# Splitting a 160-channel projection at 128, with the 32 remaining channels of four batches in four column tiles

**Profile.** One profiled execution on the slowest core, in us unless ns is written; L12 is line 12 of the kernel. 1 busy time (PEld: TensorE's weight loads), 2 busy tenths in 40 slices (PEclk: granted clock), 3 DMA queues, 4 the chain that ended last, 5 costly groups with the idle time before them and its releaser, 6 DMA issues.

```text
span 445.6 us, 14010 instructions
## 1 busy us (share of the span) xinstructions
PE 406.6 (91%) x5326; PEld 258.2 (58%) x5326; DVE 300.7 (67%) x888; ACT 219.7 (49%) x524; POOL 176.4 (40%) x480
## 2 busy tenths in 40 slices
PE   8897998999899998999999999977999899898896
PEld 4343555555455665565555556655767666676664
DVE  2415776788578777877786786766756676656653
ACT  2342444545455454555445544555656656555561
POOL 0003216545556745665455657663212242110000
PEclk9598798999999999999999999999999999999999
DMA  8674213515105024042050230414251533425143
GB/s 203 107 150 78 57 29 90 142 37 139 26 18 108 20 59 82 1 89 52 12 125 7 62 78 3 93 46 92 56 111 51 108 79 61 104 65 108 35 120 89
DMA packets 36557, 33.34 MB, mean 75 GB/s; under 512 B 6184, under 2 KB 34700, under 8 KB 36492
## 3 DMA queue, kind: packets, MB, share of 16 engines
q1 hardware_dynamic: 35948, 31.40, 31.2%
q10 hardware_dynamic: 544, 1.05, 1.3%
HBM read 5.56 MB, written 2.62 MB: 18 GB/s over the span
## 4 chain that ended last, share of the span: by engine, by line
PE 50%; DVE 24%; SPq 8%; DMA 7%; issue 5%; ACT 2%; POOL 2%; DVEq 0%; POOLq 0%
PE ps L535 20%; DVE mx L1054 10%; PE ps L694 7%; DVE wt L1023 6%; PE ps L650 5%; SPq L504 4%; DMA ca<-in_ctxT 4%; PE ps L622 3%; PE ps L803 3%; DMA qs<-mt 2%; PE ps L609 2%; PE ps L733 2%; SPq L518 2%; PE ps L753 2%; DVE ipraw L1053 2%
## 5 line engine op out<-in xcount | busy, mean ns | idle before, releaser
L934 ACT ACTIVATE pt<-ps 128x512 f32<-128x512 f32 x160 | 91.8, 596 | 51.8 <-PE ps L650 48.7
L1054 DVE TENSOR_REDUCE mx<-ps 128x8 f32<-128x480 f32 (+3 forms) x192 | 107.0, 579 | 3.8 <-PE ps L622 3.6
L694 PE MATMUL ps<-pt,gram 64*32 64x256 f32 x1280 | 86.4, 386 | 1.2 <-DVE vb L1108 0.8
L700 PE MATMUL ps<-pt,vb 64*32 64x256 f32 x640 | 85.2, 388 | 0.0
L669 PE MATMUL ps<-wt,cst 64*32 64x256 f32 x640 | 83.4, 382 | 0.0
L622 PE MATMUL ps<-ks,qs 96*128 96x128 bf16 x640 | 57.4, 222 | 4.7 <-DMA qs<-xp 2.4
L1023 DVE TENSOR_TENSOR wt<-ps,pt 128x512 f32<-128x512 f32 x80 | 54.7, 684 | 9.6 <-PE ps L694 9.6
L650 PE MATMUL ps<-qs,ks 101*128 101x256 bf16 x320 | 55.5, 278 | 4.5 <-DMA qs<-mt 3.9
L622 PEld LDWEIGHTS ps<-ks,qs 96*128 96x128 bf16 x640 | 42.0, 98 | 23.2 <-issue 10.5
L535 PE MATMUL ps<-zt,wo 80*80 80x256 f32 (+2 forms) x200 | 49.8, 373 | 0.6 <-DVE x L1130 0.6
L1008 DVE TENSOR_TENSOR qr<-ps,qp 128x256 f32<-128x256 f32 x32 | 13.6, 424 | 53.7 <-ACT qp L901 53.7
(11 more groups left out here) (113 smaller groups left out, 696.6 us busy)
## 6 DMA issues: line engine op xcount, KB each, us to landing
qs<-qp SPq DMA_DIRECT2D x96, 128.0 KB, 3.5
ks<-kp SPq DMA_DIRECT2D x96, 80.0 KB, 2.7
qs<-xp SPq DMA_DIRECT2D x96, 32.0 KB, 3.2
x<-in_xT SPq DMA_DIRECT2D x8, 320.0 KB, 5.3
out_T<-x SPq DMA_DIRECT2D x15, 160.0 KB, 2.5
ca<-in_ctxT ACTq DMA_DIRECT2D x2, 512.0 KB, 8.3
qs<-mt SPq DMA_DIRECT2D x32, 20.0 KB
wk<-in_WK SPq DMA_DIRECT2D x2, 160.0 KB, 3.8
```

Of the source, the lines that this page charges most:

```text
L694: last = nc.tensor.matmul(ps[T * hh + 32 * m:T * hh + 32 * m + 32, bank, sub * S:(sub + 1) * S], gram[keys_of(hh), r, 32 * m:32 * m + 32], ...
L700: nc.tensor.matmul(region(pair, hh), vb[0][keys_of(hh), r, v0 + VW_COLS * sub:v0 + VW_COLS * (sub + 1)], pt[keys_of(hh), r, pair, :], star ...
L934: nc.scalar.activation(pt[:, g % 2, 2 * c:2 * c + 2, :].rearrange("p a b -> p (a b)"), ps[:, 2 + (g + c) % 2, :], ACT.Exp, scale=SCALE).th ...
L1054: nc.vector.tensor_reduce(mx[:, tile, p0:p0 + np_, :], o[:, :, :, 0:nt], AX_X, ALU.max).then_inc(red_done, 1)
```

**Timings so far.**

| | us |
|---|---|
| median of three runs (447.96 to 457.8) | 457.57 |
| the profiled execution | 447.41 |
| its span, first to last instruction | 445.6 |
| TensorE busy in it | 406.6 |
| VectorE busy | 300.7 |
| ScalarE busy | 219.7 |
| GpSimd busy | 176.4 |

**Task.**

```python
q = heads(hidden_states @ W_q)                       # layer 0
scores_t = jnp.einsum('bhsd,bhtd->bhst', q, k_t) * attn_scale
probs_t = jax.nn.softmax(scores_t, axis=-1)
text_out = jnp.einsum('bhst,bhtd->bhsd', probs_t, v_t)
qsem = _l2norm(jnp.einsum('bhst,bte->bhse', probs_t, text_ehs))
sem = jnp.einsum('bhse,bne->bhsn', qsem, _l2norm(ip_ehs))
probs_ip = jax.nn.softmax(attn_scores + SEM_SCALE * sem, axis=-1) * spatial_mask
out = (text_out + probs_ip @ v_ip) @ W_out + b_out + residual
...
out = softmax(q @ k.T * sm_scale) @ v                # layer 1, all 64 keys
out = out @ Wo.T + bo + residual
```

**Patch.**

- `x` lies as 128 channels by 4096 tokens (`x`), and the other 32 channels as `x4`: 4 groups of 32 partitions, one batch of four in each, by 1024 tokens.
- The query weights are `wqm` (128 channels) and `wqp`, zeros but for the 32 rows of the batch's group, one copy for each of the four. `q` is one matmul over `x` and one over `x4`. `qx` has one matmul of 512 columns and two of 256 for a pair.
- `y` makes the first 128 output channels with two matmuls, and `ysb` is one operation. The last 32 are made by a new step, `yr`, once in four batches: four column tiles, two matmuls each, and one VectorE operation, `ysr`. For this `zt` and `wz` have five buffers.
- `x` is loaded and stored in more transfers: two for the main part, one for `x4` of four batches. Stores of layer 1 go out by pairs of batches. The query weights are loaded in three transfers, one of which repeats 32 rows four times.
- The copies that order layer 1's query weights go to ScalarE; there are ten of them, for each layer.
- All orders and banks are new. On SP the load of `x` for the second pair stands behind the first `kd` and `qd`. `q(3)` stands behind `mt(0)`; `sc.0(0)` before `q(2)`; `ql(3)` and `xl(2)` behind `neg(1)`; `st.2` and `st.3` before `rd.1` and `rd.2`; in layer 1 `zt` behind `st.4`, and `q`, `pv.1`, `pv.2` between `mt` and `y`. Three store groups of layer 1 stand among its `kd`.

```diff
 FILL_BANK = (
-    {("q", 0): 0, ("qx", 0): 0, ("sc", 0): 1, ("sc", 1): 0, ("sc", 2): 1, ("sc", 3): 0, ("sc", 4): 1,
-     ("ot", 0): 1, ("ot", 1): 0, ("zt", 0): 1, ("y", 0): 1, ("vk", 0): 0, ("vw", 0): 0, ("mt", 0): 1},
...
+    {("q", 0): 0, ("qx", 0): 1, ("yr", 0): 1, ("sc", 0): 1, ("sc", 1): 0, ("sc", 2): 1, ("sc", 3): 0,
+     ("sc", 4): 1, ("ot", 0): 1, ("ot", 1): 0, ("zt", 0): 1, ("y", 0): 1, ("vk", 0): 0, ("vw", 0): 0, ("mt", 0): 1},
...
-        x = sb("x", [HC, 2, ROWS])
+        x = sb("x", [X_MAIN, ROWS])
+        x4 = sb("x4", [128, ROWS // 4])
...
-        zt = sb("zt", [128, 2, S])
+        zt = sb("zt", [128, NZ, 2, S])
...
+            def load_main(pair):
+                rows = slice(2 * S * pair, 2 * S * pair + 2 * S)
+                sp.dma_start(x[0:HC, rows], xT[:, 0, rows]).then_inc(x_in[pair], 16)
+                sp.dma_start(x[HC:, rows], xT[0:H1, 1, rows]).then_inc(x_in[pair], 16)
+
+            def load_rest(n):
+                rows = xT[H1:, 1, 4 * S * n:4 * S * n + 4 * S].rearrange("c (i t) -> i c t", i=4)
+                sp.dma_start(x4[:, S * n:S * n + S], rows).then_inc(x4_in[n], 16)
+
+            def load_wq(n):
+                sp.dma_start(wq[0:HC, :], WQ[n, :, 0]).then_inc(wq_in, 16)
+                sp.dma_start(wq[HC:, :], WQ[n, 0:H1, 1]).then_inc(wq_in, 16)
+                sp.dma_start(wqr[:, :], WQ[n, H1:, 1].unsqueeze(0).broadcast_to([4, 32, C])).then_inc(wq_in, 16)
...
+            def store_rest(g, _):
+                n = (g - B) // 4
+                sp.wait_ge(yr_sb, g // 4 + 1)
+                rows = outT[H1:, 1, 4 * S * n:4 * S * n + 4 * S].rearrange("c (i t) -> i c t", i=4)
+                sp.dma_start(rows, x4[:, S * n:S * n + S]).then_inc(out_done, 16)
...
-                accumulate(ps[:, bank, 0:S], [(wqc[lay][:, h, 0:MAIN * R], x[:, h, rows]) for h in range(2)], q_ps)
+                steps = [(wqm[:, main], x[:, b * S:b * S + S]), rest_step(b, main, None)[1:]]
+                accumulate(ps[:, bank, 0:S], steps, q_ps)
...
+                tiles = [pair_steps(pair, slice(MAIN * R, C)) for pair in X_PAIRS[g]]
+                for k in range(3):
+                    for n, steps in enumerate(tiles):
+                        where, w, moving = steps[k]
+                        last = nc.tensor.matmul(ps[REST * n:REST * n + REST, bank, where], w, moving,
+                                                start=(k == 0), stop=(k > 0), skip_group_check=True)
...
             def project_out(g, bank, lo, hi):
-                for mh in range(2):
-                    cols = slice(mh * HC, (mh + 1) * HC)
-                    if g // B == 0:
-                        ops = [(wo0[:, cols], zt[:, 0, lo:hi]), (wz[:, g % 2, cols], zt[0:Z1, 1, lo:hi])]
-                    else:
-                        ops = [(wo1[:, h, cols], zt[0:HC, h, lo:hi]) for h in range(2)]
-                    accumulate(ps[0:HC, bank, mh * S + lo:mh * S + hi], ops, y_ps if mh else None)
...
+                accumulate(ps[:, bank, lo:hi], out_steps(g, slice(0, X_MAIN), lo, hi), y_ps)
+
+            def yr(g, _):
+                pe.wait_ge(zt_sb, g + (2 if g == LAST else 1))
+                if g // B == 0:
+                    pe.wait_ge(wz_made, g + 1)
+                bank = claim_bank(pe, "yr", g, 0)
+                tiles = [out_steps(g - 3 + n, slice(X_MAIN, C), 0, S) for n in range(4)]
+                for h in range(2):
+                    for n, steps in enumerate(tiles):
+                        last = nc.tensor.matmul(ps[32 * n:32 * n + 32, bank, 0:S], *steps[h], start=(h == 0), stop=(h == 1),
+                                                skip_group_check=True)
+                last.then_inc(yr_ps, 1)
...
+            def wqc(g, _):
+                act.wait_ge(wq_in, 16 * 6)
+                act.wait_ge(q_ps, B)
+                act.wait_ge(x_ps, 3)
+                order_weights(nc.scalar.copy, 1, (None, 0, 1, 2, 3))
...
             def ztev(g, _):
                 act.wait_ge(zt_ps, g + 1)
-                need(act, y_ps, g)
...
+                if g >= NZ:
+                    act.wait_ge(y_ps, g - NZ + 1)
+                    act.wait_ge(yr_ps, (g - NZ) // 4 + 1)
...
+                nc.vector.scalar_tensor_tensor(x[:, rows], ps[:, bank, lo:hi], bom[:, g // B:g // B + 1], x[:, rows],
+                                               ALU.add, ALU.add).then_inc(y_sb, 1)
```

**Effect.** Run time went down by 3.2%.

The changed kernel takes 436.9 us (median of four, 434.93 to 442.29); the kernel before took 454.85 us beside it (median of four, 447.96 to 457.8). The ratio is 0.968, with a 95% interval of 0.962 to 0.975: faster. The profiled execution took 434.93 us, the shortest of the four; its span went from 445.6 to 433.1, by 12.5 us. The medians lie 18 us apart, because the profiled execution of before (447.41 us) was shorter than any of the four beside the change; of the executions of before on another chip, one with a span of 445.5 us had a mean granted clock of 0.967, one with 451.5 us 0.953.

A forecast was written before the change was run, and what follows sets the result against it. Bounds: in layer 0 a TensorE part with `y`, then a VectorE part; in layer 1 the SP queue. From 447.4: -7.0 - 0.5 - 3.5 - 2.0 + 2.0 + 1.0 = -10.0, so 437; range 428 to 448.

The forecast's parts named there:

- `y` in layer 0: Output projection, layer 0: two matmuls of 128 columns gain 0.70 us a batch; 14 batches less three `yr` give 7.0 us.
- Rival D: Output projection: column tiles of `yr` run one behind the other, 3.5 us, taking all the gain; 450 us; chance 0.03.
- `wqc`: Layer 1's query weights: ten copies moved to ScalarE ahead of `gram(12)`, half hidden in idle time; loss 1.0 us (0 to 2.6).
- Start: Before the first scores: later `x` load covered or about 1 us, `q(3)`, `ql(3)`, `xl(2)` moved; loss 2.0 us.
- Layer 1: Layer 1 pairs: SP issue loop binds, cheaper `y` does not shorten it; pairs 19.23 to 18.5, gain 3.5 us.
- the last leg of the loop: Layer 1, SP's wait for the last `st`: taking `zt` out from among the `st` steps saves 0.3 of 2.81 us.
- Rival B: Layer 1 follows TensorE as well: SP stalls inside `qd` vanish, pairs give 10.6 us, total 430; chance 0.11.
- Change of layer: Between layers: `zt` still waits for GpSimd, so TensorE's gain just before is lost there; gain 0.5 us (0 to 2).
- End: After the last `kd`: four cheaper `y` and two `ysb`, less two `yr` and one store issue; gain 2.0 us (0 to 4).
- Rival A: Start and end late: `x4` and `wqr` transfers move at a quarter of the rate, +3.4 us, 441; chance 0.15.
- Rival C: Every batch: `st.2`, `st.3` ahead of `rd.1`, `rd.2` make VectorE's tables late; 447, or 456.6 if doubled; chance 0.15.

**Why the prediction was right, step by step.**

The time was forecast at 437.0 and is 436.9 us, inside the range and in the forecast's own 432 to 442. The shorter `y` of layer 0 carried it as forecast. That the number fits to 0.1 us is luck: the copies cost more than was counted, layer 1 and the end gave less, and gains at the start and on VectorE that no step had foreseen made up for it.

- **`y` in layer 0** was right in mechanism and size: 0.70 a batch, measured 0.75 (14.55 to 13.80 us, and back to 14.55 with `y` twice). The count was off: of its 14 batches 12 have their `y` before `mt(15)`, the others lie behind it, in the change of layer and the first batches of layer 1. So in the stage of the table it is 12 x 0.75 - 3 x 1.03 = 5.9 us, for 7.0 in the sum. `yr` was put at 0.92; its batches are 1.03 longer. Rival D falls: eight matmuls took about 0.9 us.
- **Collision on VectorE: missed.** The waits of the earlier trace rows before `q` were taken as VectorE's part of the batch. In five batches of before they came from `kl`; one operation lost 0.62 to 0.70 us there, 3.2 in sum. The new order on GpSimd removed that, and no step of the prediction looked at what runs beside what.
- **`wqc`: mis-sized.** 1.0 (0 to 2.6) was counted; it cost 3.4 us in the profile. The ten copies took 2.9 us, from 211.33 to 214.19, where 2 were counted; the idle time ahead of `gram`, 0.78 us with the copies moved away, hides less than the one counted. That leaves about 2.0 us, as in the run with the second load moved; the other 1.4 came with the half clock behind the wait.
- **Start: wrong sign.** +2.0 was counted, -4.2 measured. Three terms were feared (the load, `q(3)`, `ql(3)`). With the load back `mt(0)` is 2.9 us later, and for the other two places the profile shows nothing won by moving them back; in the step from the second `mt` to the third, 11.80 us before and 13.77 after, something was lost, which the table counts to layer 0. Missed altogether was the clock. From 13 to 23 us, before and after (PEclk, the granted clock, is the third number from the end):

```profile
13.00:23.00 10.00, 9.25 (x15) 4.40 (x16) 5.11 (x19) 3.70 (x9) 0.00 (x0) 0.50 0.53 105
```

```profile
13.00:23.00 10.00, 8.47 (x41) 4.58 (x40) 5.69 (x15) 5.53 (x15) 0.37 (x1) 1.00 0.68 102
```

  The eight matmuls of the earlier trace rows took 6.44 us at half clock before, 3.60 after, 2.8 us less, and they start 1.3 us earlier (17.50 to 16.21): the work ahead of them runs at full clock too, and the wait for the context, which the prediction called long and which was 0.34 us of TensorE's time, is gone. These two make nearly the whole 4.2 us, so up to `mt(0)` the new place of the load and the rest of the new order about cancel. The earlier trace rows had the clock of the first 10 us only. Another stretch of half clock is in both kernels; the row of before, then of after:

```profile
40.00:50.00 10.00, 9.22 (x76) 4.28 (x84) 4.32 (x11) 3.22 (x8) 0.83 (x1) 0.51 0.42 87
```

```profile
32.00:41.00 9.00, 6.80 (x33) 2.99 (x32) 4.24 (x15) 1.65 (x4) 3.33 (x9) 0.50 0.39 89
```

  So one stretch went and one stayed. (Before had one more, at half clock from 72 to 74 us, in a step 1.4 us longer than after.) Why the first went stays open: TensorE has a wait of 1.5 us for `xr` in both kernels there (1.47 until 13.41, 1.53 until 15.27), and no experiment has half clock from 13 to 23 us.
- **Layer 1**: the loop over SP was the right bound for the later pairs, with a mean of 18.68 us against a floor of 18.5. What brought the pairs down from 19.23, the last leg of the loop or something else in the new order, no run separates. But the bound does not hold over all pairs: the first batches follow TensorE (with `y` twice in layer 1, the steps to `mt(20)` and `mt(22)` are 0.87 and 0.68 us longer), and right behind the change of layer the steps to `mt(18)` and `mt(19)` grew, 11.29 for 10.94 and 9.63 for 8.89 us. So it is -2.2 instead of -3.5. Rival B falls: the mean stayed far from 17.5.
- **Change of layer**: -0.5 counted, -0.3 measured; the wait for GpSimd is there as counted on, 1.71 us for 1.73.
- **End**: -2.0 counted, -0.7 measured; with `y` twice it is 2.4 longer, where the working had 4.4 for `y` and `ysb`.
- **Rival A** did not come: the second part of the context was there when `q(1)` was done, and no wait names the loads of `x4` or `wqr`; the work on the first part starts 0.7 us later than before (6.53 for 5.86), behind a wait of 1.28 us. On how many engines they ran, no run tells. **Rival C** did not either; a plain batch is 0.75 us shorter, all that `y` gives. Its description was half wrong: `st.3` stood ahead of `rd.2` before, too, and only `st.2` moved.

So the sum missed the profiled gain by 2.5 us: -6.2 at the start, and +0.8, +0.2, +1.3 and +1.3 behind it. Inside layer 0, 3.2 us unforeseen on one side, and 2.4 us too little for `wqc` and 1.1 too much for `y` on the other, nearly cancelled.

**What to carry to other kernels.**

Price a shorter step in each stage by what closes the loop there: the same 0.88 us was worth 0.75 in a batch of layer 0 and 0.06 in each of the five late batches of layer 1 measured above, where issues on one queue set the time. When an order is rewritten, look in the timelines for operations of one line whose duration changes from batch to batch, and at what ran beside them: such a time moves with the order, and no busy share shows it. Copies that are put on another engine belong into a wait of that engine, not ahead of the step that others wait for.

**What the runs showed of the hardware.**

- A VectorE operation with two SBUF inputs (0.22 us alone) ended only with the GpSimd operation of 1.16 us beside it: 0.84 to 1.21 us. Operations with an input from PSUM kept their 0.69.
- Two float32 matmuls of 64 stationary columns that write to different halves of the partitions ran side by side: four of them, over 256 tokens each, took 1.00 us to the next step, two of 128 columns 1.08, four of 128 columns 1.83.
- Of runs with the same wait of 2 us at 213 us, some had the clock at half behind it (0.50 from 217 to 219 us, a step of 17.22 us) and some not (1.00 from 212 to 222, a step of 15.79), so one profile's price of a wait is a sample.
